# The sum of x1 and fb2: made once per sequence by GpSimd and kept as a second array in memory

### Which function is being tuned?

```python
x = L0_attn_x                                        # (32, 256, 128) f32
x = _layernorm(x + attention(x), axis=-1)            # 16 heads, rotary, causal; this is x1
# feed-forward: 8 experts, top 2 of softmax(x1 @ Wr), 320 tokens held per expert
y_fb = gelu(x1 @ fw1 + fb1) @ fw2 + fb2              # for tokens that overflow an expert
y    = sum over the held experts of w_e * (gelu(x1 @ W1[e] + b1[e]) @ W2[e] + b2[e])
x    = _layernorm(x1 + where(overflow, y_fb, y), axis=-1)
```

### Which lines change?

A second array in memory, x1_biased_rows, and two tiles for it are added. In the attention part GpSimd adds fb2 to each sequence's x1 (between its selects 7 and 8, at stage 5), and the sync queue stores the sum one step later. The feed-forward steps read this array in place of x1_rows, so all 16 adds of fb2 there go, with their semaphores; the gathers for the experts and held tokens still read x1_rows. fb2 gets a semaphore of its own for its load, ScalarE's layer norm waits for the add of two sequences before, and the first read of the feed-forward part waits for all stores of both arrays.

```diff
--- before.py
+++ after.py
@@ -103,7 +103,9 @@
     x1_dram = nc.dram_tensor("x1_rows", [BATCH * T, D], F32, kind="Internal").ap()
     x1_seq = x1_dram.rearrange("(b s p) d -> b p s d", p=P, s=QB)
 
-    x1_wide = x1_dram.rearrange("(m s p) d -> m p s d", p=P, s=WIDE // P)
+    x1_biased_dram = nc.dram_tensor("x1_biased_rows", [BATCH * T, D], F32, kind="Internal").ap()
+    x1_biased_seq = x1_biased_dram.rearrange("(b s p) d -> b p s d", p=P, s=QB)
+    x1_wide = x1_biased_dram.rearrange("(m s p) d -> m p s d", p=P, s=WIDE // P)
     out_rows = out.rearrange("b t d -> (b t) d")
     out_wide = out_rows.rearrange("(m s p) d -> m p s d", p=P, s=WIDE // P)
     y_dram = nc.dram_tensor("kept_outputs", [TOP_K * KEPT, D], F32, kind="Internal").ap()
@@ -169,6 +171,7 @@
         minus_half = sb("minus_half", [P, 4])
         minus_one = sb("minus_one", [P, 4])
         x1 = [sb(f"x1_{i}", [P, QB, D]) for i in range(2)]
+        x1_biased = [sb(f"x1_biased{i}", [P, QB, D]) for i in range(2)]
         x1T = [sb(f"x1T_{i}", [D, T]) for i in range(2)]
         x1T_all = sb("x1T_all", [D, BATCH * T])
         logits = sb("logits", [P, BATCH * QB, 8])
@@ -338,8 +341,9 @@
         h_ps = sem("h_ps")
         gelu_sb = sem("gelu_sb")
         ff_ps = sem("ff_ps")
-        fb2_sb = sem("fb2_sb")
-        fb2_late = sem("fb2_late")
+        fb2_in = sem("fb2_in")
+        biased_sb = sem("biased_sb")
+        biased_dma = [sem(f"biased_dma{i}") for i in range(2)]
         ln2 = sem("ln2")
         rstd2_sb = sem("rstd2_sb")
         out_sb = sem("out_sb")
@@ -386,11 +390,10 @@
         moe_loads = [(fw1, "fw1"), (fw2, "fw2"), (fb1, "fb1"), (b1, "b1"), (minus_later, "minus_later"), (ones_bf, "ones_bf"),
                      (ones_row, "ones_row"), (iota, "iota"), (group_start, "group_start"), (expert_no, "expert_no"),
                      (place, "place"), (val_parts, "token_no")]
-        MOE_CONSTS = 16 * (len(moe_loads) + 2)
+        MOE_CONSTS = 16 * (len(moe_loads) + 1)
         RANK_STEPS = 4
         SLOT_PARTS_READ = 13
         TOP2_STEPS = 13
-        FB2_BY_POOL = 10
         ff_hidden_bank, expert_hidden_bank, ff_out_bank = bank[0:2], bank[2:4], bank[4:6]
         rank_bank, kept_bank, slot_bank, expert_out_bank, xgT_bank = bank[6:8], bank[7], bank[6], bank[6], bank[7]
 
@@ -472,7 +475,7 @@
             def later_loads(n):
 
                 if n == 1:
-                    sp.dma_start(fb2[:, :], ins["L0_ffn_fb2"].partition_broadcast(P)).then_inc(moe_in, 16)
+                    sp.dma_start(fb2[:, :], ins["L0_ffn_fb2"].partition_broadcast(P)).then_inc(fb2_in, 16)
                     sp.dma_start(b2[:, :, :], ins["L0_ffn_b2"].partition_broadcast(P)).then_inc(moe_in, 16)
                 elif n < 6:
                     for dst, name in moe_loads[n - 2::4]:
@@ -566,6 +569,12 @@
                 sp.dma_start(x1_seq[bass.ds(z.n, 1)].rearrange("o p s d -> p (o s) d"),
                              x1[z.par][:, :, :]).then_inc(x1_dma[z.par], 16)
 
+            def store_biased(z):
+
+                sp.wait_ge(biased_sb, z.n + 1)
+                sp.dma_start(x1_biased_seq[bass.ds(z.n, 1)].rearrange("o p s d -> p (o s) d"),
+                             x1_biased[z.par][:, :, :]).then_inc(biased_dma[z.par], 16)
+
             def constants(f):
                 if 1 <= f.least < 6:
                     later_loads(f.least)
@@ -582,12 +591,16 @@
                 each(q, 0, read_stacks, 0, 1)
                 each(q, 2, read_shift)
                 each(q, 0, read_stacks, 1, GROUPS)
+                each(q, 6, store_biased)
                 each(q, 0, constants)
 
             pipeline(sp, step)
 
             sp.wait_ge(x1_dma[0], 16 * (BATCH // 2))
             sp.wait_ge(x1_dma[1], 16 * (BATCH // 2))
+
+            for i in range(2):
+                sp.wait_ge(biased_dma[i], 16 * (BATCH // 2))
 
             def load_x1(m):
                 if m >= 2:
@@ -1095,6 +1108,7 @@
                 if w.least >= 2 and qb == 0:
                     act.wait_ge(x1T_ps, w.n - 1)
                     act.wait_ge(x1_dma[w.par], w.half * 16)
+                    act.wait_ge(biased_sb, w.n - 1)
                 act.activation(x1[w.par][:, qb, :], resid[:, qb, :], ACT.Identity, bias=minus_mean[:, qb:qb + 1],
                                scale=rstd[:, qb:qb + 1]).then_inc(x1_sb, 1)
 
@@ -1476,19 +1490,10 @@
                 dve.scalar_tensor_tensor(slot_in[:, e, :], rank, float(e * CAP - 1), keep[:, :], ALU.add,
                                          ALU.mult).then_inc(ranks, 1)
 
-            def add_fb2(m):
+            def residual_sum(m):
+
+                dve.wait_ge(ff_ps, m + 1)
                 dve.wait_ge(x1_in_dma[m % 2], 16 * (m // 2 + 1))
-                dve.tensor_tensor(x1_in[m % 2][:, :, :], x1_in[m % 2][:, :, :],
-                                  fb2[:, :].rearrange("p (o d) -> p o d", o=1).to_broadcast([P, WIDE // P, D]),
-                                  ALU.add).then_inc(fb2_late, 1)
-
-            def residual_sum(m):
-
-                dve.wait_ge(ff_ps, m + 1)
-                if m < FB2_BY_POOL:
-                    dve.wait_ge(fb2_sb, m + 1)
-                else:
-                    dve.wait_ge(fb2_late, m - FB2_BY_POOL + 1)
                 if m >= 2:
                     dve.wait_ge(out_sb, m * 4 - 4)
                 dve.tensor_tensor(resid2[m % 2][:, :, :], ff_out_bank[m % 2][:, :], x1_in[m % 2][:, :, :],
@@ -1746,14 +1751,12 @@
             copy_inputs(4)
             expert_bias(2)
             copy_inputs(5)
-            add_fb2(10)
             ff_residual(10)
             expert_bias(3)
             copy_inputs(6)
             expert_bias(4)
             copy_inputs(7)
             expert_bias(5)
-            add_fb2(11)
             expert_bias(6)
             expert_bias(7)
 
@@ -1786,21 +1789,17 @@
                     dve.tensor_scalar(y_kept[0][:, g, :], y_kept[0][:, g, :], mean_var3[:, g, 0:1], rstd3[:, g:g + 1],
                                       ALU.subtract, ALU.mult).then_inc(kept_out, 1)
 
-            add_fb2(12)
             ff_residual(11)
-            add_fb2(13)
             ff_residual(12)
             combine_rows(0)
             combine_rows(1)
             normalise_rows(0)
             normalise_rows(1)
-            add_fb2(14)
             ff_residual(13)
             combine_rows(2)
             combine_rows(3)
             normalise_rows(2)
             normalise_rows(3)
-            add_fb2(15)
             ff_residual(14)
             ff_residual(15)
 
@@ -1854,10 +1853,22 @@
                 pool.wait_ge(x1T_sb, w.n + 1)
                 pool.tensor_copy(x1T_all[:, bass.ds(w.n * T, T)], x1T[w.par][:, :]).then_inc(x1T_kept, 1)
 
+            def add_ff_bias(z):
+                if z.least == 0:
+                    pool.wait_ge(fb2_in, 16)
+                pool.wait_ge(x1_sb, z.n * QB + QB)
+                if z.least >= 2:
+                    pool.wait_ge(biased_dma[z.par], z.half * 16)
+                pool.tensor_tensor(x1_biased[z.par][:, :, :], x1[z.par][:, :, :],
+                                   fb2[:, :].rearrange("p (o d) -> p o d", o=1).to_broadcast([P, QB, D]),
+                                   ALU.add).then_inc(biased_sb, 1)
+
             def step(q):
                 each(q, 3, select, 0, 1, 2)
                 each(q, 6, keep_x1T)
-                each(q, 3, select, 3, 4, 5, 6, 7, 8)
+                each(q, 3, select, 3, 4, 5, 6, 7)
+                each(q, 5, add_ff_bias)
+                each(q, 3, select, 8)
                 each(q, 1, add_bo)
                 each(q, 3, select, 9)
                 each(q, 4, deviation)
@@ -1873,12 +1884,6 @@
                 pool.tensor_tensor(minus_mean2[:, :], mean_var2[:, :, 0], minus_one[:, :], ALU.mult).then_inc(rstd2_sb, 1)
                 pool.wait_ge(rstd2_sb, m * 3 + 2)
                 pool.tensor_tensor(minus_mean2[:, :], minus_mean2[:, :], rstd2[:, :], ALU.mult).then_inc(rstd2_sb, 1)
-
-            def add_fb2(m):
-                pool.wait_ge(x1_in_dma[m % 2], 16 * (m // 2 + 1))
-                pool.tensor_tensor(x1_in[m % 2][:, :, :], x1_in[m % 2][:, :, :],
-                                   fb2[:, :].rearrange("p (o d) -> p o d", o=1).to_broadcast([P, WIDE // P, D]),
-                                   ALU.add).then_inc(fb2_sb, 1)
 
             def read_kept(first, end):
                 if first == 0:
@@ -1915,16 +1920,11 @@
                                             oob_is_err=False).then_inc(ye_dma[pair % 2], 16)
 
             pool.wait_ge(moe_in, MOE_CONSTS)
-            add_fb2(0)
-            add_fb2(1)
             for m in range(6):
                 deviations(m)
-                add_fb2(m + 2)
-            add_fb2(8)
             read_kept(0, 4)
             deviations(6)
             read_inputs(0)
-            add_fb2(9)
             deviations(7)
             read_inputs(1)
             deviations(8)
```

(10 more changed lines are left out.)

### What did one profiled run look like?

How to read it: one execution, slowest core, us unless ns; L and a number is a source line. 1 busy time by engine, 2 the same in 40 slices (tenths; PEclk the granted TensorE clock), 3 DMA queues, 4 the chain that set the end, 5 groups by cost and what they waited for, 6 DMA issues and landing times. The chain is left out here.

```text
span 717.8 us, 20945 instructions
## 1 busy us (share of the span) xinstructions
PE 611.3 (85%) x6874; PEld 400.6 (56%) x6874; DVE 500.9 (70%) x1349; ACT 399.4 (56%) x837; POOL 387.0 (54%) x680
## 2 busy tenths in 40 slices
PE   1168888999999999999999999987898899899910
PEld 0024455666666666666666666554566566677710
DVE  7266676888888888888888888737799973123740
ACT  0114566677777776776776677675444534533520
POOL 8003454565665565565665665654124666776234
PEclk9997999999999999999999999999999999999975
DMA  2343334333333333333233333100321223542411
GB/s 64 73 119 94 102 94 109 78 81 84 90 77 89 80 80 89 77 84 90 72 85 88 74 86 81 34 18 10 110 59 30 60 67 109 154 131 72 132 44 35
DMA packets 95639, 57.53 MB, mean 80 GB/s; under 512 B 20438, under 2 KB 86311, under 8 KB 95568
## 3 DMA queue, kind: packets, MB, share of 16 engines
q1 hardware_dynamic: 93672, 53.14, 28.6%
q0 software_dynamic: 1920, 3.79, 1.7%
HBM read 32.04 MB, written 25.07 MB: 80 GB/s over the span
## 5 line engine op out<-in xcount | busy, mean ns | idle before, releaser
L1841 POOL TENSOR_SCALAR_AFFINE_SELECT probs<-probs 128x256 f32<-128x256 f32 (+1 forms) x384 | 190.0, 500 | 182.9 <-ACT probs L1055 172.1
L1055 ACT ACTIVATE probs<-bank 128x512 f32<-128x512 f32 x384 | 215.5, 597 | 60.2 <-PE bank L746 60.0
L1315 DVE TENSOR_REDUCE row_max<-bank 128x2 f32<-128x512 f32 (+8 forms) x384 | 192.8, 550 | 42.5 <-PE bank L723 40.6
L746 PE MATMUL bank<-q_ring,KM 128*128 128x256 bf16 (+1 forms) x1024 | 143.6, 249 | 14.1 <-DMA q_ring<-shift_out 9.3
L746 PEld LDWEIGHTS bank<-q_ring,KM 128*128 128x128 bf16 x1024 | 70.3, 98 | 75.1 <-issue 35.2
L710 PE MATMUL bank<-KM,q_ring 128*32 128x512 bf16 (+6 forms) x1536 | 95.6, 336 | 12.5 <-DMA KM<-stacked_parts 7.2
L761 PE MATMUL bank<-probs,V 128*32 128x256 f32 x1024 | 81.2, 390 | 2.1 <-POOL probs L1841 2.1
L1068 ACT ACTIVATE KM<-bank,fb 128x512 f32<-128x512 f32 x64 | 43.4, 685 | 55.0 <-PE bank L815 53.5
L815 PE MATMUL bank<-x1T_all,fw 128*128 128x512 f32 x128 | 65.5, 635 | 0.4 <-ACT KM L1068 0.4
L884 PEld LDWEIGHTS bank<-fw,KM 128*128 128x128 f32 x512 | 60.6, 194 | 4.5 <-issue 4.1
L884 PE MATMUL bank<-fw,KM 128*128 128x128 f32 x512 | 62.2, 279 | 0.0
(11 more groups left out here) (184 smaller groups left out, 1008.0 us busy)
## 6 DMA issues: line engine op xcount, KB each, us to landing
stacked_parts<-parts SPq DMA_DIRECT2D x128, 64.0 KB, 2.1
KM<-stacked_parts SPq DMA_DIRECT2D x128, 48.0 KB
q_ring<-stacked_parts SPq DMA_DIRECT2D x96, 48.0 KB
x_in<-in_L_attn_x SPq DMA_DIRECT2D x32, 128.0 KB, 2.2
stacked_parts<-parts SPq DMA_DIRECT2D x32, 128.0 KB, 2.0
x_rows<-x SPq DMA_DIRECT2D x32, 128.0 KB, 1.9
x_in<-x_rows SPq DMA_DIRECT2D x16, 256.0 KB, 3.1
w<-in_L_ffn_W SPq DMA_DIRECT2D x16, 256.0 KB, 3.1
```

The lines of the kernel that those rows point to most:

```text
L746: mm = pe.matmul(score_ps[i % 2][:, h * width:(h + 1) * width], KM[b.mod][:, first + h, j, kb * P:(kb + 1) * P], QS[b.mod][:, j, kb * P:T] ...
L1055: act.activation(probs[:, i, :], score_ps[i % 2][:, :], ACT.Exp, scale=SCALE).then_inc(p_sb, 1)
L1315: reduced = dve.tensor_reduce(row_max[:, s, g0:g0 + count], max_ring[u % 2][:, at:at + count * keys].rearrange("p (g k) -> p g k", k=keys) ...
L1841: pool.affine_select(out=diag, in_=diag, pattern=[[0, heads], [1, P]], compare_op=ALU.is_ge, fill=0.0, base=0, channel_multiplier=-1).then ...
```

### How fast was the old version?

| what | value |
|---|---|
| time, median of 3 | 716.06 us |
| profiled execution: time, span | 719.49 us, 717.8 us |
| busy: TensorE, VectorE, ScalarE, GpSimd | 611.3, 500.9, 399.4, 387.0 us |
| mean granted TensorE clock | 0.964 |
| L1831 GpSimd, add of bo, 128x256 | x32, 726 ns median |
| L1879 GpSimd, add of fb2, 128x512 | x10, 1260 to 2252 ns, from 507.2 to 594.1 us |
| L1481 VectorE, add of fb2, 128x512 | x6, 682 ns median, from 624.9 to 686.0 us |
| L1841 GpSimd, causal select in attention | x384, 500 ns mean, 182.9 us idle before them |

### Did it help?

The edit saved 0.95% of the run time.

The changed kernel takes 709.8 us, the median of 4 runs (707.73 to 710.18), against 716.25 us (714.98 to 717.11): a ratio of 0.9905 with a 95% interval of 0.9881 to 0.993, so 0.7 to 1.2% faster. The profiled execution of before took 719.49 us, more than its median, and that of after 709.5 us; the two traces therefore differ by more (10.2 us of span) than the medians do.

A forecast was written before the change was run, and what follows sets the result against it. VectorE was taken to set the pace in routing and first feed-forward steps (79.2 of 85 us busy), TensorE in attention (408 of 425). Sum: 716.06 - 3.8 - 1.7 - 0.5 - 1.3 + 0.5 = 709.3 us, range 706 to 714.

The forecast's parts named there:

- main cause: Feed-forward part: ten GpSimd adds of 128x512 leave; what matters is what they do to VectorE while they run.
- the gain: Feed-forward part: 7.3 us won by taking out the ten GpSimd and six VectorE adds.
- the price: 0.5 us allowed for the attention part's adds and second store and the later start of the first read.
- The four products: Feed-forward part: four val_hot products take 2.31 us beside a GpSimd add, 1.23 without; 3.8 us counted.
- The first two adds: They stretch two small VectorE operations from 0.2 us to 0.91 and 1.19, before a TensorE wait: 1.7 us back.
- The third: Third GpSimd add meets a 128x512 VectorE product (1.74 us against 0.68); perhaps 0.5 us counts.
- The two VectorE adds in the tail: They stand in VectorE's queue at 0.69 and 0.68 us; removing them wins 1.3 us.
- the other four VectorE adds: Feed-forward part: they stand where VectorE has idle time; no gain counted.
- What the prediction feared: Attention part: each add holds up VectorE by up to 0.4 us in 32 sequences, 721.6 us; slower: chance 0.07.
- The prediction's gap of about 0.7 us a sequence: Attention part: the 32 GpSimd adds, about 0.73 us each, fit before GpSimd's next wait of about 0.7 us.

### Why was the prediction right, and where its terms were not?

The prediction was 709.3 us (706 to 714), and 709.8 us was measured. The kernel is faster mainly because ten GpSimd adds no longer hold up VectorE in the feed-forward part: with ten such adds put back, read by nobody, it took 8.2 us more. The direction and this main cause held. Two parts of the sum were wrong by about 4 us each, in opposite directions: the gain (7.3 us forecast, 11.4 measured) and the price (0.5 forecast, 4.4 measured). That they cancelled, and the figure came out within 0.5 us, is luck.

**Main cause: held, and shown by a run.** The claim was that GpSimd's 128x512 adds cost time by holding up VectorE, which sets the pace while tokens are ranked and the one-hot products are built. In the trace of before a product took 2.31 us beside an add and 1.23 us otherwise. With ten adds put back into the changed kernel, on a tile that nobody reads, the product took 2.30 us again and the time went from 709.8 to 717.98 us. With powers of 128x4 at the same places the products stayed at 1.23 us and the stretch up to the last of them kept the changed kernel's pace (62.51 against 62.48 us after the end of the attention part; 69.78 with the adds). So 7.3 of the 7.8 us by which the adds lengthened the feed-forward part in the traces came up to that point, where a full list on GpSimd cost nothing. The Trainium skill states a mechanism for this ("SBUF — State Buffer", section "SBUF: two separate sides"): VectorE and GpSimd share a pair of ports, and when an operation of VectorE with two inputs in SBUF meets one of GpSimd that reads SBUF, whichever starts first keeps the pair to its end. The trace nearly agrees: a product that started 1.20 us before the add's end took 1.07 us longer.

**The size of its terms: near.** The four products were put at 3.8 us and gave 4.29 (the stretch from the first to the last val_hot matmul, 26.86 to 22.57 us). The first two adds were put at 1.7 and gave 1.71 (first token count 6.53 to 4.82 us after the attention part). The third was put at 0.5 and gave 0.50 (from the first count to the first val_hot matmul, 35.59 to 35.09 us; the 35.59 is from the attention part of the change alone, where the adds stood and the clock held). The two VectorE adds in the tail were put at 1.3 and gave 1.21 (31.40 to 30.19 us from the residual sum of step 12 to the scatter).

**The step that failed in the gain: that these terms were all of it.** They make 7.7 us; the feed-forward part gained 11.3 us in the traces, and 11.4 us in the runs (705.43 us with that part's change alone, against 716.87). In the trace of before TensorE waited 2.90 us for the first ranking and 2.55 us for the first gathered rows, and after both its granted clock fell (0.75 in the five us from 510, 0.71 in the five from 595). The same four matmuls took 3.13 us there and 1.96 after the change. Before:

```profile
511.46 0.20 PE L892 MATMUL bank<-eligible,minus_later 128*128 128x64 bf16 x1 [2.90 <-DVE eligible L1455]
...
511.89 3.13 PE L815 MATMUL bank<-x1T_all,fw 128*128 128x512 f32 x4
...
593.24 0.55 PE L925 MATMUL bank<-ident,V 128*128 128x128 f32 x3 [2.55 <-DMA V<-x_rows,slot_at]
```

After:

```profile
510.86 0.20 PE L905 MATMUL bank<-eligible,minus_later 128*128 128x64 bf16 x1 [1.18 <-DVE eligible L1469]
...
511.29 1.96 PE L828 MATMUL bank<-x1T_all,fw 128*128 128x512 f32 x4
...
586.51 0.55 PE L938 MATMUL bank<-ident,V 128*128 128x128 f32 x3 [1.77 <-DMA V<-x_rows,slot_at]
```

With waits of 1.18 and 1.77 us the clock stayed at 1.00, which gave 0.56 and 1.65 us in these two traces. A ninth add ran beside VectorE's routing of slots, where an operation took 1.25 us in place of 0.56; the stretch from the last val_hot matmul to the first gathered rows became 0.78 us shorter with the change, and with unread adds put back it was within 0.07 us of before again. The last 0.59 us came in the expert part, between the second gathered rows and the residual sum of step 12, and go with VectorE's own adds: that stretch took 67.66 us in both traces that have them and 66.98 to 67.34 in the six that do not. So the prediction's step that the other four VectorE adds stand in idle time missed by about as much. 7.71 + 0.56 + 1.65 + 0.78 + 0.59 = 11.29 us, which is the table's difference taken apart by stretches.

The five-us stretches around the first gathered rows show the clock (columns: busy time of the five engines, then the granted clock, the DMA share and GB/s). Before:

```profile
590.00:595.00 5.00, 2.45 (x20) 2.26 (x19) 1.16 (x2) 1.16 (x4) 4.06 (x5) 0.94 0.37 102
595.00:600.00 5.00, 5.00 (x18) 3.44 (x18) 1.44 (x10) 1.81 (x4) 3.83 (x6) 0.71 0.23 66
```

After, with the first gathered rows at 586.51 us:

```profile
585.00:590.00 5.00, 3.42 (x23) 2.75 (x23) 2.58 (x11) 0.78 (x3) 3.86 (x6) 1.00 0.42 113
590.00:595.00 5.00, 4.87 (x16) 2.60 (x17) 0.43 (x1) 3.84 (x7) 3.78 (x5) 1.00 0.44 118
```

**The step that failed in the price: that adds and store fit the attention part for 0.5 us.** The attention part alone made the kernel 3.4 us slower (720.27 against 716.87 us), and without it the changed kernel was 4.4 us faster (705.43 against 709.8). What the prediction feared, VectorE held up in each sequence, was not found: the statistics of 128x128 took 0.49 us beside an add, two of them, as without it, and over the last 19 sequences the changed kernel lost 0.36 us on the kernel before (253.12 against 252.76 us). The changed kernel's timeline there:

```profile
315.91 0.73 POOL L1862 TENSOR_TENSOR x_biased<-x,fb 128x256 f32<-128x256 f32 x1
315.99 0.49 DVE L1306 BATCH_NORM_STATS2 stats<-resid 128x6 f32<-128x128 f32 x2
```

The loss lies before that, while the software pipeline settles. There TensorE waits for the rows of shift_out, which attention sends through memory and back: between 100 and 190 us six times in the changed kernel, two of them here, and three times (two of any size) without the attention part:

```profile
117.04 0.61 PE L759 MATMUL bank<-q_ring,KM 128*128 128x256 bf16 x4 [1.93 <-DMA q_ring<-shift_out]
...
159.70 0.61 PE L759 MATMUL bank<-q_ring,KM 128*128 128x256 bf16 x4 [0.81 <-DMA q_ring<-shift_out]
```

The prediction's gap of about 0.7 us a sequence is that of a settled sequence (0.69 us at 305 us in the trace of before, 0.33 at 100 us). With the 32 adds alone the kernel took 705.94 us, 0.5 us more than with neither. With the stores alone, of tiles that nobody waits for, it took 708.17 us, but between 704.14 and 710.79.

The store's share shows in the traces. Of eight kernels traced, five have the second store. From the seventh to the thirteenth sequence these took 81.5 to 82.3 us, and the three without it 79.6 to 80.4, with or without the adds in either group: 1.9 us more by the means, with three or four waits for the rows of shift_out between 140 and 190 us against none or one. Why the store delays these rows is not shown; it may matter that the sync queue's list, which also issues them, has no gap while the pipeline settles.

The rest of the 4.4 us stays open. What comes ahead of the seventh sequence does not follow the store: GpSimd's add there started at 126.6 us with neither store nor adds and also with both of them (the attention part alone), and at 128.8 to 130.4 us in the five traces, the kernel before among them, whose clock fell behind a wait for these rows near 117 us. A single trace of each kernel cannot tell how often that happens.

**A smaller surprise: GpSimd's list.** Before, it was not late: GpSimd waited 0.67 us for VectorE ahead of the gathers for the experts. With VectorE faster and small powers in the adds' places the list was late: the kernel took 713.54 us against 709.8, as the first gathered rows came 2.27 us later and the clock fell after a wait of 4.01 us. So taking the adds out of GpSimd's list was needed to keep 3.7 us of the gain, though it was not its main source.

### What carries over to other kernels?

An elementwise operation on GpSimd that looks free, since nobody waits for it, can cost VectorE most of its length: look for operations of one line that take two durations, and at what runs beside the long ones. Price the move of such work by a trace of the stretch where it lands, the filling and settling of a pipeline included, and not by one settled round of it. When the pace of one engine changes, list again which waits behind it become the longest, and which of them let TensorE's clock fall.

### What did the runs show of the hardware that was not expected?

TensorE's granted clock fell after some waits and not after others of the same length. In the feed-forward part it fell after 2.55, 2.90, 3.14, 3.40 and 4.01 us, and stayed at 1.00 after 2.48 us (the unread adds, at the gathered rows) and 3.02 us (the attention part alone, at the first count). Near 117 us in the attention part it fell after 1.93 us (the changed kernel, 0.84 and 0.82 in the two stretches of 5 us from 115) and stayed at 1.00 after 1.95 us (the attention part alone). A fall in the feed-forward part cost 0.6 to 2.7 us in the matmuls behind it. The Trainium skill ("TensorE: Matmul & The Clock Gate", section "Part 1: The HAM clock gate (the "warmup" mystery)") says that the clock follows how busy the array has lately been; the falls named here all come after a wait, which agrees.

GpSimd's own small operations wait as well: a product of 128x4 took 1.07 us beside VectorE's one-hot products and 0.20 us elsewhere in the same trace, before the change and after it.
